# RWKV time mix on one core: scores of near pairs in 32 x 32 blocks on column quarters of TensorE

### Which function is being tuned?

```python
def _wkv6(r, k, v, w, u):
    def step(S, inputs):
        rt, kt, vt, wt = inputs
        kv = kt[..., :, None] * vt[..., None, :]
        y = jnp.einsum('bhi,bhij->bhj', rt, S + u[None, :, :, None] * kv)
        S = wt[..., :, None] * S + kv
        return (S, y)
    ...
x = _layernorm(x + time_mix(x, ...))
x = _layernorm(x + cross_attention(x, ctx_512, ...))
x = _layernorm(x + local_layers(x, ...))
```

### What does the change do?

Steps 0 to 5 (pairs inside blocks of 32 tokens) are computed as 32 x 32 blocks: four blocks of a tile stand side by side on the column quarters of the array and land in the four partition quarters of one PSUM bank, so that a step fills one bank and one masked copy a step takes it into a new tile `near`. Step 6 (`beside`) and step 7 (`across`) have no pairs to be masked out and are copied by ScalarE into S. Four placing copies, two on ScalarE and two on VectorE, take `near` into S. The masks shrink from 128 x 8 x 128 to 128 x 6 x 32. S is cleared by GpSimd, the last `kp` is made by VectorE, and every `kp` is made for left halves alone.

```diff
--- before.py
+++ after.py
@@ -116,6 +116,11 @@
+    SUB = 32
+    NEAR = 5
@@ -131,7 +136,7 @@
     wts = sb("wts", [P, 5 * P + 64])
     w2 = sb("w2", [P, 4, P])
     dw2 = sb("dw2", [64, P])
-    masks = sb("masks", [P, LEVELS, P], I32)
+    masks = sb("masks", [P, NEAR + 1, SUB], I32)
     xx = sb("xx", [P, N])
     mixed = sb("mixed", [P, 4, N])
     m = sb("m", [P, N])
@@ -144,6 +149,7 @@
     suf = sb("suf", [P, N])
     rp = [sb(f"rp{i}", [P, RH, N]) for i in range(2)]
     kp = [sb(f"kp{i}", [P, N]) for i in range(2)]
+    near = sb("near", [P, HALF])
     S = sb("S", [P, 4 * HALF])
     SX = sb("SX", [P, 2 * HALF])
     Y = sb("Y", [P, N])
@@ -168,7 +174,9 @@
         sp.dma_start(wts[:, :], t["tm_w"]).then_inc(s["in"], 16)
         sp.dma_start(w2[:, :, :], t["tm_w2"]).then_inc(s["in"], 16)
         sp.dma_start(dw2[:, :], t["tm_dw2"]).then_inc(s["in"], 16)
-        sp.dma_start(masks[:, :, :], t["tm_masks"]).then_inc(s["consts"], 16)
+        for q in range(P // SUB):
+            own = slice(q * SUB, (q + 1) * SUB)
+            sp.dma_start(masks[own, :, :], t["tm_masks"][own, 0:NEAR + 1, own]).then_inc(s["consts"], 16)
         sp.dma_start(g["ident"][:, :], t["ident"]).then_inc(s["consts"], 16)
         sp.dma_start(g["identb"][:, :], t["identb"]).then_inc(s["consts"], 16)
         sp.dma_start(g["ones"][:, :], t["ones"]).then_inc(s["consts"], 16)
@@ -177,22 +185,32 @@
         for dst, src in g["xa"]["loads"]:
             sp.dma_start(dst, t[src]).then_inc(g["xa"]["in"], 16)
-    NCONST = 6 * 16
+    NCONST = (5 + P // SUB) * 16
+    grid = S[:, :].rearrange("p (n t) -> p n t", t=P)
+    blocks = lambda a: a.rearrange("p (n t) -> p n t", t=SUB)
+    def place(copy, q):
+        own = slice(q * SUB, (q + 1) * SUB)
+        return copy(grid[own, :, own], blocks(near[own, :]))
     @block.gpsimd
     def _(pool):
+        nc.gpsimd.memset(S[:, :], 0.0).then_inc(s["prep"], 1)
+        nc.gpsimd.memset(near[:, :], 0.0).then_inc(s["prep"], 1)
+        nc.gpsimd.memset(kp[1][:, :], 0.0).then_inc(s["prep"], 1)
         for f in range(4):
             pool.wait_ge(s["mulx"], 2 * (f + 1))
             nc.gpsimd.tensor_tensor(mixed[:, f, :], mixed[:, f, :], x[:, :], ALU.add).then_inc(s["addx"], 1)
         pool.wait_ge(s["kev"], 2)
-        for lv in range(1, LEVELS):
+        for lv in range(1, LEVELS - 1):
             pool.wait_ge(s["suf"], lv)
+            pool.wait_ge(s["prep"], 6)
             if lv >= 2:
                 pool.wait_ge(s["gps"], lv)
-            left = lambda a: a[:, :] if lv <= 2 else halves(a, 1 << lv)[:, :, 0, :]
+            left = lambda a: halves(a, 1 << lv)[:, :, 0, :]
             nc.gpsimd.tensor_tensor(left(kp[lv % 2]), left(K), left(suf), ALU.mult).then_inc(s["kpr"], 1)
     @block.vector
@@ -205,7 +223,6 @@
         dve.wait_ge(s["vec_in"], 16)
         nc.vector.scalar_tensor_tensor(yc[:, :], xx[:, :], vec[:, 0:1], x[:, :], ALU.mult, ALU.add).then_inc(s["xxx"], 1)
         nc.vector.memset(R2[:, :, :], 0.0).then_inc(s["prep"], 1)
-        nc.vector.memset(S[:, :], 0.0).then_inc(s["prep"], 1)
         nc.vector.memset(suf[:, :], 1.0).then_inc(s["prep"], 1)
         for f in range(4):
             for c in range(2):
@@ -223,25 +240,17 @@
             if step:
                 dve.wait_ge(s["gcp"], step)
+            if step == 0:
+                nc.vector.copy_predicated(blocks(near[:, :]), masks[:, 0:1, :].broadcast_to([P, HALF // SUB, SUB]),
+                                          blocks(ps[0][:, :])).then_inc(s["gcp"], 1)
+                return
             h = 1 << (step - 1)
-            right = lambda a: a.rearrange("p (n b h m) -> p n b h m", b=P // (2 * h), h=2, m=h)[:, :, :, 1, :]
-            mask = masks[:, step, :].rearrange("p (n b h m) -> p n b h m", n=1, b=P // (2 * h), h=2, m=h)[:, :, :, 1, :]
-            for c in range(2):
-                for q in range(2):
-                    i = nc.vector.copy_predicated(right(S[:, (2 * c + q) * HALF:(2 * c + q + 1) * HALF]),
-                                                  mask.broadcast_to([P, 4, P // (2 * h), h]),
-                                                  ps[4 * (step % 2) + c][:, q * 2 * P:(q + 1) * 2 * P].rearrange("p (n b m) -> p n b m", n=4, m=h))
-            i.then_inc(s["gcp"], 1)
-
-        def diagonal():
-            dve.wait_ge(s["gps"], 1)
-            for h in range(4):
-                i = nc.vector.copy_predicated(S[:, h * HALF:(h + 1) * HALF].rearrange("p (n t) -> p n t", t=P),
-                                              masks[:, 0:1, :].broadcast_to([P, 4, P]), ps[h][:, :].rearrange("p (n t) -> p n t", t=P))
-            i.then_inc(s["gcp"], 1)
+            right = lambda a: a.rearrange("p (n b h m) -> p n b h m", b=SUB // (2 * h), h=2, m=h)[:, :, :, 1, :]
+            nc.vector.copy_predicated(right(near[:, :]), right(masks[:, step, :]).broadcast_to([P, HALF // SUB, SUB // (2 * h), h]),
+                                      ps[step][:, 0:HALF // 2].rearrange("p (n b m) -> p n b m", n=HALF // SUB, m=h)).then_inc(s["gcp"], 1)
         dve.wait_ge(s["wev"], 2)
-        dve.wait_ge(s["prep"], 4)
+        dve.wait_ge(s["prep"], 6)
         dve.wait_ge(s["rev"], 4)
         for lv in range(1, LEVELS):
             mm = 1 << (lv - 1)
@@ -257,9 +266,16 @@
                                     wv[:, :, 1:2].broadcast_to([P, n, mm]), ALU.mult).then_inc(s["suf"], 1)
             nc.vector.tensor_tensor(halves(pre, mm)[:, :, 1, :], halves(pre, mm)[:, :, 1, :],
                                     wv[:, :, 0:1].broadcast_to([P, n, mm]), ALU.mult).then_inc(s["pre"], 1)
-            nxt = bp[1 + (lv - 1) % 2]
-            nc.vector.tensor_tensor(nxt[:, :n].rearrange("p (n o) -> p n o", o=1), wv[:, :, 0:1], wv[:, :, 1:2],
-                                    ALU.mult).then_inc(s["bpr"], 1)
+            if lv < LEVELS - 1:
+                nxt = bp[1 + (lv - 1) % 2]
+                nc.vector.tensor_tensor(nxt[:, :n].rearrange("p (n o) -> p n o", o=1), wv[:, :, 0:1], wv[:, :, 1:2],
+                                        ALU.mult).then_inc(s["bpr"], 1)
+            if lv in (LEVELS - 1,):
+                dve.wait_ge(s["suf"], lv)
+                if lv >= 2:
+                    dve.wait_ge(s["gps"], lv)
+                nc.vector.tensor_tensor(halves(kp[lv % 2], 2 * mm)[:, :, 0, :], halves(K, 2 * mm)[:, :, 0, :],
+                                        halves(suf, 2 * mm)[:, :, 0, :], ALU.mult).then_inc(s["kpr"], 1)
             dve.wait_ge(s["pre"], lv)
             if lv >= 3:
                 dve.wait_ge(s["gps"], lv)
@@ -268,11 +284,11 @@
                 i = nc.vector.tensor_tensor(right(rp[lv % 2][:, h:h + 1, :])[:, 0], right(R2[:, h:h + 1, :])[:, 0],
                                             halves(pre, 2 * mm)[:, :, 1, :], ALU.mult)
             i.then_inc(s["rpr"], 1)
-            if lv == 1:
-                diagonal()
-            else:
+            if lv <= NEAR + 1:
                 select(lv - 1)
-        select(LEVELS - 1)
+        dve.wait_ge(s["gcp"], NEAR + 1)
+        for q in (2, 3):
+            place(nc.vector.tensor_copy, q).then_inc(s["xev"], 1)
         for c in range(2):
             dve.wait_ge(s["yev"], c + 1)
@@ -308,16 +324,28 @@
         for c in range(2):
             act.wait_ge(s["vps"], c + 1)
             nc.scalar.copy(V[:, col[c]], ps[4 + c][:, :]).then_inc(s["vev"], 1)
-        act.wait_ge(s["prep"], 2)
+        act.wait_ge(s["prep"], 6)
         for c in range(2):
             act.wait_ge(s["rps"], c + 1)
             for h in range(RH):
                 r = slice(h * RD, (h + 1) * RD)
                 nc.scalar.copy(R2[r, h, col[c]], ps[6 + c][r, :]).then_inc(s["rev"], 1)
         nc.scalar.preload_act_table_set(LN_EXP)
+        act.wait_ge(s["gps"], NEAR + 2)
+        for q in (0, 2):
+            to = slice((q + 1) * SUB, (q + 2) * SUB)
+            own = slice(q * SUB, (q + 1) * SUB)
+            nc.scalar.copy(grid[own, :, to], blocks(ps[NEAR + 1][own, :])).then_inc(s["xev"], 1)
+        act.wait_ge(s["gcp"], NEAR + 1)
+        for q in (0, 1):
+            place(nc.scalar.copy, q).then_inc(s["xev"], 1)
+        act.wait_ge(s["gps"], NEAR + 3)
+        for c in range(2):
+            nc.scalar.copy(grid[0:RD, 8 * c:8 * (c + 1), RD:P],
+                           ps[(7, 0)[c]][0:RD, :].rearrange("p (n t) -> p n t", t=RD)).then_inc(s["xev"], 1)
         act.wait_ge(s["gps"], LEVELS + 1)
         for c in range(2):
-            nc.scalar.copy(SX[:, col[c]], ps[c][:, :]).then_inc(s["xev"], 1)
+            nc.scalar.copy(SX[:, col[c]], ps[1 + c][:, :]).then_inc(s["xev"], 1)
         for c in range(2):
             act.wait_ge(s["yps"], c + 1)
             nc.scalar.copy(Y[:, col[c]], ps[4 + c][:, :]).then_inc(s["yev"], 1)
@@ -362,45 +390,58 @@
             nc.tensor.matmul(ps[6 + c][:, :], W["r"], mixed[:, 3, col[c]], start=True, stop=True).then_inc(s["rps"], 1)
         def scores(step, kk, rr):
-
-            h = 1 << (step - 1)
```

(49 more changed lines are left out.)

### What did one profiled run look like?

The page is one execution under the profiler, slowest core; times in us unless marked ns, Lnnn a source line. Parts: engine busy times, 40 slices in busy tenths (PEclk is TensorE's granted clock), DMA queues, the critical chain, the costliest instruction groups (busy, mean ns, idle before and its releaser), DMA issues.

```text
span 1084.0 us, 46210 instructions
## 1 busy us (share of the span) xinstructions
PE 1024.1 (94%) x18734; PEld 861.4 (79%) x18734; DVE 856.1 (79%) x1963; ACT 748.7 (69%) x1713; POOL 610.2 (56%) x596
## 2 busy tenths in 40 slices
PE   7677999969999999999999999999999999999986
PEld 2564777648888888888888888888888888888873
DVE  5875555449988888888888888888888888888863
ACT  2204465547777878788787887778787887878864
POOL 3225335156656666666666666666666666666630
PEclk9867899989999999999999999999999999999998
DMA  3003000034435433444334443344443444434320
GB/s 108 1 1 110 3 12 13 15 93 108 122 95 145 116 102 101 121 131 123 103 94 128 134 116 102 92 122 133 126 109 92 117 122 126 116 101 107 97 59 20
DMA packets 156485, 101.24 MB, mean 93 GB/s; under 512 B 13904, under 2 KB 154064, under 8 KB 156432
## 3 DMA queue, kind: packets, MB, share of 16 engines
q1 hardware_dynamic: 156432, 100.48, 34.6%
HBM read 70.56 MB, written 25.82 MB: 89 GB/s over the span
## 4 chain that ended last, share of the span: by engine, by line
PE 76%; ACT 1%; DVE 1%; issue 0%; DVEq 0%; ACTq 0%
PE psum L1175 15%; PE psum L1180 8%; PE psum L1232 8%; PE psum L1214 7%; PE psum L1204 7%; PE psum L1223 6%; PE psum L1241 4%; PE psum L1235 4%; PE psum L1224 4%; PE psum L1278 3%; PE psum L1279 3%; PE psum L1266 3%; PE psum L1197 2%; PE psum L1261 1%; PE psum L1258 1%; PE psum L1295 0%
## 5 line engine op out<-in xcount | busy, mean ns | idle before, releaser
L1480 POOL TENSOR_TENSOR la_qk<-la_qk,la_rn 128x512 f32<-128x512 f32 x192 | 200.2, 1043 | 213.2 <-ACT la_rn L1603 211.4
L1463 POOL TENSOR_TENSOR la_qk<-la_t 128x512 f32<-128x512 f32 x192 | 244.7, 1275 | 43.7 <-DVE la_t L1371 40.8
L1175 PE MATMUL psum<-la_Wqkv,la_xs 128*128 128x256 f32 x768 | 198.8, 382 | 10.1 <-DVE la_xs L1329 5.4
L1370 DVE TENSOR_TENSOR la_t<-psum,la_tab 128x512 f32<-128x512 f32 x192 | 132.7, 691 | 42.6 <-PE psum L1175 36.8
L1175 PEld LDWEIGHTS psum<-la_Wqkv,la_xs 128*128 128x128 f32 x768 | 140.3, 191 | 28.7 <-issue 11.9
L1379 DVE TENSOR_REDUCE la_sf<-la_sq 128x8 f32<-128x512 f32 x192 | 130.4, 679 | 20.0 <-ACT la_sq L1538 18.1
L1538 ACT ACTIVATE la_sq<-psum 128x512 f32<-128x512 f32 x192 | 114.3, 595 | 33.0 <-DVE la_t L1371 27.1
L1516 ACT COPY la_V<-psum 128x256 f32<-128x256 f32 x192 | 71.3, 372 | 91.1 <-PE psum L1180 89.0
L1371 DVE TENSOR_TENSOR la_t<-psum,la_tab 128x512 f32<-128x512 f32 x192 | 130.7, 681 | 0.0
L1180 PEld LDWEIGHTS psum<-la_Wqkv,la_xs 128*128 128x128 f32 x768 | 116.5, 192 | 9.9
L1180 PE MATMUL psum<-la_Wqkv,la_xs 128*128 128x128 f32 x768 | 117.2, 275 | 0.0
(11 more groups left out here) (274 smaller groups left out, 2115.9 us busy)
## 6 DMA issues: line engine op xcount, KB each, us to landing
la_VW<-la_VD SPq DMA_DIRECT2D x384, 128.0 KB, 2.8
la_VD<-la_V SPq DMA_DIRECT2D x96, 256.0 KB, 2.1
la_Wqkv<-in_la_wqkv SPq DMA_DIRECT2D x48, 192.0 KB, 2.8
la_Wo<-in_la_wo SPq DMA_DIRECT2D x48, 64.0 KB, 2.3
la_W<-in_la_w SPq DMA_DIRECT2D x6, 341.0 KB, 3.1
la_xf<-Z SPq DMA_DIRECT2D x23, 64.0 KB, 1.9
la_xf<-Z SPq DMA_DIRECT2D x23, 63.8 KB, 2.0
la_W<-in_la_w SPq DMA_DIRECT2D x6, 192.0 KB, 2.7
```

The lines of the kernel that those rows point to most:

```text
L1175: o = nc.tensor.matmul(ps[0][:, i * 2 * P:(i + 1) * 2 * P], xs[:, i * P:(i + 1) * P], Wqkv[:, p, 0:2 * P], start=True, stop=True)
L1370: nc.vector.tensor_tensor(t1[a][:, :], ps[0][:, :], tab[:, bass.ds(j // B * 2 * HALF, HALF)], ALU.mult).then_inc(s["t1"], 1)
L1463: nc.gpsimd.tensor_tensor(swap(qk[p % 4]), swap(t1[a]), swap(t2[a])[:, :, ::-1, :], ALU.add).then_inc(s["rot"], 1)
L1480: nc.gpsimd.tensor_tensor(heads(qk[p % 4][:, :]), heads(qk[p % 4][:, :]), bc(rn[a][:, :], LD), ALU.mult).then_inc(s["qk"], 1)
```

### How long did it take before?

| | us |
|---|---|
| median of 3 runs | 1083.85 (1083.33 to 1088.46) |
| the profiled execution's own time | 1085.83 |
| its span | 1084.0 |
| busy in the span: TensorE, VectorE, ScalarE, GpSimd | 1024.1, 856.1, 748.7, 610.2 |

### What happened to the run time?

The kernel now needs 1.2% less time.

| | before | changed |
|---|---|---|
| median, us | 1086.1 (4 runs, 1083.33 to 1088.46) | 1073.09 (4 runs, 1070.50 to 1075.76) |
| the profiled execution, time and span | 1085.83, 1084.0 | 1070.5, 1068.7 |

The ratio is 0.9881, with a 95% interval of 0.9838 to 0.9925: 8 to 18 us faster. The kernel before stood at 1083.85 us with its first three runs; a fourth, of 1088.35 us, moved its median to 1086.1. Later sets of runs put it at 1084.14 us (17 runs) and 1084.39 us (7 runs), so its own median moves by 2 us.

What follows compares the result with a forecast made beforehand. VectorE was taken to pace the time mix's serial chain up to V. Copies 8.7, way to V 1.4 and last level 0.6 sum to 10.7 us; less 0.4 for added copies and 0.4 for clock, net 9.9: 1074.0 us (1071.0 to 1077.5).

Steps and rivals of the forecast that it cites:

- the largest term: VectorE's masked copies, steps 0 to 5: one copy a step instead of four takes 8.7 us off the chain.
- The last level: VectorE's last level: the 1.23 us product is dropped, a multiply of about 0.65 us comes in, 0.6 us off.
- The way from the last `rp` to V: Last score matmuls: steps 6 and 7 leaving VectorE save 1.4 us of waiting; 0.4 us given back for added copies.
- The clock behind the stretch: Behind the stage: shorter bursts may keep the granted clock low for longer; 0 to 3 us allowed, 0.4 in the sum.
- The way to slower: TensorE, six steps: without overlap of loads and matmuls, 7.0 us a step, kernel near 1091 us; chance of slower 0.03.
- The prediction's premise: Time mix up to V: nothing in the 1,000 us behind overlaps it, so the kernel should lose what its chain loses.

### Why the prediction came out as it did

The prediction was 1074.0 us (1071.0 to 1077.5), 9.9 us below the 1083.85 us of the kernel before; measured were 1073.09 us, with a ratio of 0.9881 (0.9838 to 0.9925). The time and the direction were right, and so was the largest term. One term of 2.2 us was missing from the sum, and two were put too high, by 0.5 and 0.2 us. That the median came within 1 us of the forecast is in part luck: these errors partly cancel, and whole runs of one kernel lie 5 us apart.

"The stretch" is again the time from the first product of `suf` to the first matmul with V, 43.65 us before and 31.91 us after; VectorE's chain in it ends with the last `rp`, 39.04 and 28.08 us from its start.

**Main cause: fewer masked copies on VectorE's serial chain.** The prediction said that VectorE paces the seven levels and that one masked copy a step instead of four takes 8.7 us off. The steps now take one copy of 0.72 us where four took 2.41, or one of 0.42 where four took 1.41. With four copies a step put back into the changed kernel, and nothing else, the chain grew by 8.5 us, 8.2 of them in the copies, and the kernel took 1080.94 us instead of 1073.09; its fastest run (1080.08 us) was slower than the slowest of the changed kernel (1075.76 us). Between the traces before and after, the copies of steps 0 to 5 went from 10.8 to 2.7 us, each counted to the start of the next instruction: 8.2 us less. The prediction had 0.5 us more because it took the length of a copy, of which about 0.1 us lies under the start of the next instruction (a copy of 0.42 us holds the chain for 0.33).

**Missing from the sum: GpSimd's product is half as wide at levels 1 and 2.** The change makes `kp` for left halves alone, and the prediction gave that no price, since GpSimd was waiting for VectorE. But VectorE's small product of `bp` runs beside GpSimd's `kp` and ends only after it: 2.84 and 2.58 us long before, beside `kp` products of 2.66 and 2.75 us. With the full width put back into the changed kernel, the stretch grew by 2.3 us, from 31.9 to 34.2 us. With every `kp` on VectorE and GpSimd idle, `bp` took 0.17 us instead of 1.23 at the sixth level. The page SBUF — State Buffer of the Trainium skill (SBUF: two separate sides) says that a VectorE instruction with two SBUF inputs and a GpSimd instruction that reads SBUF exclude each other, and that the one that starts first has the shared ports for its whole length. The trace of the kernel before agrees: where GpSimd's product ran from 40.53 to 43.28 us, the product of `bp`, started at 40.98, ended at 43.56 us. The trace of the changed kernel does not agree at level 2: GpSimd's product started first, at 35.55 us, and still `bp` (from 36.00 us) took 0.41 us and the two `rp` behind it 1.27 us, while GpSimd took 3.20 instead of 1.65 us. With the same instructions at this level, in the kernel with the block matmuls issued twice, `bp` waited, for 1.49 us. So which of the two waits can differ between executions; what decides it is not shown.

**The last level.** Predicted 0.6 us for a `kp` multiply in place of the last `bp`. From start to start the two take 0.60 us (56.02 to 56.62) and 1.16 us (68.79 to 69.95), so 0.56 us were gained.

**The way from the last `rp` to V: mis-sized.** Predicted were 1.4 us less, with 0.4 us given back for the copies that were added, so 1.0 us. It fell from 4.61 us (71.23 to 75.84) to 3.83 us (57.90 to 61.73), 0.8 us less. The added copies did not cost it: VectorE placed its two in 0.87 us under the last score matmuls, and ScalarE was done at 59.41 us, before the last score matmuls ended at 60.57 us. TensorE did: it was on step 7 (3.65 us) until 58.3 us, so that the scores between tiles still began 0.3 us after the last `rp` (1.5 us before), and they took 2.33 us instead of 1.97.

**The clock behind the stretch.** 0.4 us were in the sum for it. From the first matmul with V to the end of the time mix it took 14.35 us, 13.82 us before: 0.5 us more. All of it is the output projection, four matmuls in 3.29 us against 2.76 us, with a mean granted clock of 0.59 over them (72.0 to 75.4 us) against 0.81 (86.1 to 89.0 us). It repeats: three variants of the changed kernel with one copy a step took 14.33 to 14.75 us, while a second trace of the kernel before, the kernel before with GpSimd's left halves, and the changed kernel with four copies a step took 13.37 us each. So 0.5 to 1.0 us are lost here; by which way the shorter stretch leads to the lower clock was not tested.

**The way to slower** was that 64 loads and matmuls a step would not overlap and cost 7.0 us, TensorE setting the pace. They took 1.08 us, 17 ns each, though one load lasts 144 ns. With the block matmuls issued twice the stretch grew by 0.3 us, which is the wait of `bp` at level 2 and not the matmuls. The page TensorEngine Tiling (Array Packing) of the Trainium skill (Key Properties) says that loads and matmuls of different tiles of the array can run in parallel. The trace agrees for the four column quarters used here.

**The sum, and what the runs leave open.** The copies (8.2 us), the halves (2.2: `bp` 3.0 us shorter, less 0.8 us that VectorE then lost waiting for GpSimd's `kp`), the last level (0.6) and the way to V (0.8) make 11.7 us before rounding, and the stretch became 11.7 us shorter. With 0.5 us lost behind it, 11.2 us are left. The traces differ by 15.3 us. Of that, 2.4 us lie ahead of the stretch and are not the change: the 16 matmuls of L343 took 9.38 us in one trace of the kernel before and 7.13 us in another of the same kernel. Another 1.7 us lie in the cross attention and the six layers, 994.3 us before and 992.6 us after, a part that took 992.4 to 996.0 us in six further traces of kernels that are alike there. So the traces put the change at about 11 us. The medians are 13 us apart, or 11 us with the kernel before at its later 1084.14 us, and the difference lies within what whole runs of one kernel differ by, 5 us. What makes the cross attention and the layers move by 3 us was not looked into.

The prediction's premise, that the kernel loses what the chain loses, held for the change and did not hold for a part of it alone. With GpSimd's left halves alone in the kernel before, the chain lost 1.9 us and the stretch only 0.5, because its last score matmuls ran at a granted clock of 0.50 and took 3.40 us, against 1.97 us at 1.00; its time, 1084.45 us against 1084.14, did not move beyond its interval of 0.1%. Why the clock was lower there was not shown.

### What carries over to other kernels?

On a serial chain count the instructions of its pacing engine and how many of the elements they pass over are wanted: matmuls of the wanted blocks alone, on column quarters that fill the four partition quarters of one bank, turned four masked copies into one. Before calling a second engine's work hidden, look at whether a small instruction of the pacing engine ends whenever the other engine's ends; then its length is the other's, and halving the other's work shortens the chain. Measure such gains on the stretch itself, where the same kernel gave 43.65 us twice, while whole runs of it differed by 5 us.

### What did the runs show of the hardware?

- A VectorE product of 128 x 16 elements took 1.23 us beside a GpSimd product of 1.64 us that had started before it, and 0.17 us with GpSimd idle. VectorE's products of `suf` and `pre`, of 0.68 us, stayed at that length.
- Which of the two engines waits can differ with the same instructions on both: at level 2, with GpSimd's product started 0.45 us before `bp`, `bp` took 0.41 us and GpSimd 3.20 us in the changed kernel, and `bp` 1.49 us and GpSimd 1.65 us with the block matmuls doubled.
- Moving GpSimd's products of 1.65 us onto VectorE, at 0.60 us each, made the stretch 2.7 us shorter, 2.3 us of them up to the last `rp`: on the chain it cost less than waiting for them.
- The same 16 matmuls of 512 columns, after the same instructions, took 7.13, 9.09, 9.38 or 9.49 us in different executions, which moved all behind them by about 2 us. The granted clock read 1.00 under them at 7.13 us and at 9.38 us.
- In the changed kernel the granted TensorE clock was 0.59 of full speed from 30 to 57 us; in the kernel before it was 0.77 from 31 to 60 us. Both are averages over the two levels, 0.50 and 1.00. Bursts of the same 64 block matmuls took 0.75 us at 34.4 us and 1.08 us from 38.8 us on. Twice the block matmuls raised it only to 0.67 (29 to 60 us; 0.61 with them once).
